# First stage: the f32 convolution split over quarters of the array, context by image, one bank for turned probabilities

**Profile.** How to read it: one execution, slowest core, us unless ns; L and a number is a source line. 1 busy time by engine, 2 the same in 40 slices (tenths; PEclk the granted TensorE clock), 3 DMA queues, 4 the chain that set the end, 5 groups by cost and what they waited for, 6 DMA issues and landing times. The chain is left out here.

```text
span 4896.6 us, 86666 instructions
## 1 busy us (share of the span) xinstructions
PE 4184.2 (85%) x28487; PEld 2989.4 (61%) x28487; DVE 3828.8 (78%) x7647; ACT 2043.5 (42%) x3732; POOL 2181.1 (45%) x1507
## 2 busy tenths in 40 slices
PE   3699988889899888898699999987888878878885
PEld 2577777777777777777577777763333333433331
DVE  4677777777777787787488888874988988988886
ACT  1444444444444444443144444434434434434441
POOL 2444444443444444444000000002888888888887
PEclk9999999999999999999899999997989989988996
DMA  2002133332222333331344444542343343344332
GB/s 55 14 26 51 35 68 68 68 68 65 43 52 46 68 68 68 68 67 42 87 135 136 136 136 136 137 119 39 58 83 71 57 83 71 57 80 74 57 58 43
DMA packets 623376, 354.24 MB, mean 72 GB/s; under 512 B 555168, under 2 KB 583840, under 8 KB 616736
## 3 DMA queue, kind: packets, MB, share of 16 engines
q1 hardware_dynamic: 510112, 323.92, 26.3%
q0 software_dynamic: 112896, 25.74, 6.1%
HBM read 241.46 MB, written 151.46 MB: 80 GB/s over the span
## 5 line engine op out<-in xcount | busy, mean ns | idle before, releaser
L1682 POOL DMA_INDIRECT y_out<-codes_d,code x768 | 1197.1, 1559 | 276.9 <-issue 182.8
L1116 PE MATMUL psum<-lev_hi,mats 112*112 112x448 f32 x2560 | 791.1, 391 | 32.9 <-DVE lev_lo L1231 28.1
L534 POOL TENSOR_TENSOR prob<-prob,top 98x784 f32<-98x784 f32 x256 | 384.6, 1502 | 728.6 <-DVE top L828 728.6
L1497 PE MATMUL psum<-codes,x_s 64*128 64x512 f32 x1536 | 503.5, 736 | 221.1 <-DVE code L1781 216.4
L1116 PEld LDWEIGHTS psum<-lev_hi,mats 112*112 112x112 f32 x2560 | 450.9, 178 | 147.9 <-issue 33.6
L542 POOL TENSOR_TENSOR prob<-prob,inv 98x784 f32<-98x784 f32 x256 | 381.7, 1512 | 350.4 <-DVE inv L849 350.4
L1781 DVE FIND_INDEX8 code<-best,psum 128x8 uint32<-128x512 f32 x784 | 534.6, 690 | 2.1 <-issue 2.1
L1774 DVE MAX8 best<-psum 128x8 f32<-128x512 f32 x784 | 505.1, 685 | 27.1 <-issue 15.8
L659 PE MATMUL psum<-k_heads,q_diag 128*98 128x196 f32 x2048 | 414.2, 348 | 123.2 <-issue 55.5
L597 ACT ACTIVATE prob_t<-psum 98x392 f32<-98x392 f32 x512 | 227.5, 494 | 674.1 <-PE psum L681 674.0
L1116 PE MATMUL psum<-lev_lo,mats 112*112 112x448 f32 x1280 | 497.9, 389 | 0.0
(11 more groups left out here) (188 smaller groups left out, 8466.6 us busy)
## 6 DMA issues: line engine op xcount, KB each, us to landing
bands_d<-parts_d SPq DMA_DIRECT2D x56, 756.0 KB, 10.7
mats<-bands_d SPq DMA_DIRECT2D x128, 245.0 KB
ctx_d<-ctx_t SPq DMA_DIRECT2D x16, 1792.0 KB, 11.1
x_in<-in_x SPq DMA_DIRECT2D x16, 1568.0 KB, 7.4
resid_d<-x SPq DMA_DIRECT2D x16, 1568.0 KB, 5.9
gated_d<-acc SPq DMA_DIRECT2D x64, 392.0 KB, 2.9
x_in<-resid_d SPq DMA_DIRECT2D x16, 1568.0 KB, 6.8
g_in<-gated_d SPq DMA_DIRECT2D x16, 1568.0 KB, 15.1
```

Of the source, the lines that this page charges most:

```text
L534: pool.tensor_tensor(rows[h], rows[h], top[b][:, cols[h]].unsqueeze(2).broadcast_to([2 * TOK, HSC, TOK]), ALU.subtract).then_inc(less_top, 1)
L1116: ins = pe.matmul(bank[NB * l + h][0:RPW, 0:IH * RP], mats[l][b][:, part, o, :], x, start=(o == 0 and n == 0), stop=(o == NMAT[l] - 1 and ...
L1497: pe.matmul(banks[m], x_s[g % 2][p, k, :], codes[p, :], start=True, stop=False)
L1682: pool.indirect_dma_start(dst, None, codes_d, bass.IndirectOffsetOnAxis(ap=code[j % RING][m][:, 0:1], axis=0), compute_op=ALU.add).then_in ...
```

**Old kernel.**

| What | Value |
|---|---|
| Median of three runs | 4899.2 us |
| Profiled execution, its own time and its span | 4898.32 us, 4896.6 us |
| First stage's full iterations, 400 to 2200 us | PE 1606.2 us busy of 1800, DVE 1386.9, ACT 806.5, POOL 746.8 |
| Granted clock there | 0.95 |
| Convolution matmul, 448 columns float32r, start to start at full clock | 0.21 us |
| Waits of DVE for the convolution (L875), 500 to 2100 us | 218.3 us in 67 waits |
| Waits of DVE for scores (L822), same stretch | 102.1 us in 90 waits |
| Score rows of one pair, start to start | 14.1 to 24.7 us, together 141 us |

**Computes.**

```python
x = x + window_attention(_gn(x))      # 7x7 windows, 4 heads
x = x + einsum(conv3x3(_gn(x), kernel) + bias, W)
# third block begins: y = _gn(x) @ Wf + bf, split into q, ctx, gates
# ctx then goes through three gated depthwise convolutions
x = x + focal_modulation(_gn(x))
x = x + nearest_code(_gn(x))          # 512 codes
```

**Change tried.** The convolution becomes plain f32: one unsplit padded input `x_pad` and one 64-column weight for each tap. For two blocks of 7 image rows and two images, four matmuls of 64 x 64 x 392 go each to its own quarter of the array; the second block's results land on the other image's partitions, and VectorE adds each half separately. Four such pairs of blocks replace seven chunks. The products that stand ahead of `qk(R + 2)` are now six or three taps, by the table `CONV_AT`. Context is computed for each image alone, in four groups of seven instead of ten of three, into the convolution's two banks; a group waits until the one before is taken. Turned probabilities use one bank, and scores and transposes alternate by group. The split on ScalarE and GpSimd is gone.

```diff
-        w_conv_hi = sb("w_conv_hi", [128, KS * KS, 128], F32R)
-        w_conv_lo = sb("w_conv_lo", [128, KS * KS, 128], F32R)
-        w_ctx = sb("w_ctx", [128, 2 * C + 2 * NG])
+        w_conv = sb("w_conv", [128, KS * KS, C])
+        w_ctx = sb("w_ctx", [128, C + NG])
...
-            x_hi = sb("x_hi", [128, PADW, PADW], F32R, ctx=ph)
-            x_lo = sb("x_lo", [128, PADW, PADW], F32R, ctx=ph)
+            x_pad = sb("x_pad", [128, PADW, PADW], ctx=ph)
+            conv_parts = sb("conv_parts", [128, WPR, 6], ctx=ph)
...
-            FG = 3
-            NFG = -(-RP // FG)
-            CTX_AHEAD = 5
-
-
-            CONV_AT = {(1, "A"): 0, (2, "A"): 1, (3, "A"): 2, (4, "A"): 3, (4, "B"): 4, (5, "A"): 5, (6, "A"): 6}
-            NPROD = 3 * KS * KS
-            EARLY = 6
-
-            SPLIT_AT = {(1, "mid"): (0, 1), (1, "end"): (2,), (2, "mid"): (3,), (3, "mid"): (4,), (4, "mid"): (5,), (5, "mid"): (6,)}
-
-
-            qkv_bank, score_bank, tail_bank, turn_bank, head_bank = bank[0:2], bank[2:4], bank[4], bank[5:7], bank[7]
-            ctx_bank = (tail_bank, *turn_bank)
+            FG = 7
+            NFG = RP // FG
+            CTX_AHEAD = 2
+            FC = C + NG
+
+
+
+
+            NCONV = WPR // 2
+            CONV_AT = {(1, "A"): (0, 0, 6), (2, "A"): (0, 6, 9), (2, "B"): (1, 0, 3), (3, "A"): (1, 3, 9),
+                       (4, "A"): (2, 0, 6), (5, "A"): (2, 6, 9), (5, "B"): (3, 0, 3), (6, "A"): (3, 3, 9)}
+
+
+            qkv_bank, score_bank, tail_bank, turn_bank, head_bank = bank[0:2], bank[2:4], (bank[4], bank[6]), bank[5], bank[7]
...
+            def conv_rows(p):
+
+                return 2 * WS * p + (p > 0), min(2 * WS * (p + 1) + 1, HW)
...
-                                       turn_bank[g % 2][0:2 * TOK, 0:2 * SC], ACT.Copy).then_inc(t_taken, 1)
+                                       turn_bank[0:2 * TOK, 0:2 * SC], ACT.Copy).then_inc(t_taken, 1)
...
-                        pe.wait_ge(t_taken, 4 * R + g + 1)
+                        pe.wait_ge(t_taken, 4 * R + g + TAKEN0)
                         for e in (0, 1):
                             for hp in (0, 1):
                                 n = 2 * e + hp
-                                ins = pe.transpose(turn_bank[g % 2][0:2 * TOK, 2 * TOK * n:2 * TOK * n + 2 * TOK],
+                                ins = pe.transpose(turn_bank[0:2 * TOK, 2 * TOK * n:2 * TOK * n + 2 * TOK],
...
-                def conv(t, c, lo=0, hi=NPROD):
-
-
-
-                    n = NCH * t + c
+                def conv(t, p, lo=0, hi=KS * KS):
+
+                    n = NCONV * t + p
                     if lo == 0:
                         pe.wait_ge(conv_ready, n + 1)
-                        if c > 0:
+                        if p > 0:
                             pe.wait_ge(conv_taken, n)
-                    for i in range(lo, hi):
-                        tap, part = divmod(i, 3)
+                        elif not isinstance(t, int) or t > 0:
+                            pe.wait_ge(ctx_taken, NFG * t)
+                        pe.sem_inc(passed, 1)
+                    for tap in range(lo, hi):
                         dy, dx = divmod(tap, KS)
-                        w, src = ((w_conv_hi, x_hi), (w_conv_hi, x_lo), (w_conv_lo, x_hi))[part]
-                        ins = pe.matmul(tail_bank[:, 0:CH], w[:, tap, :],
-                                        src[:, CH_ROWS * c + dy:CH_ROWS * c + dy + CH_ROWS, dx:dx + HW],
-                                        start=(i == 0), stop=(i == NPROD - 1))
-                    if hi == NPROD:
+                        for image in (0, 1):
+                            for block in (0, 1):
+                                p_in = slice(C * image, C * image + C)
+                                half = image ^ block
+                                row = WS * (2 * p + block) + dy
+                                ins = pe.matmul(tail_bank[block][C * half:C * half + C, 0:ROWPOS], w_conv[p_in, tap, :],
+                                                x_pad[p_in, row:row + WS, dx:dx + HW],
+                                                start=(tap == 0), stop=(tap == KS * KS - 1))
+                    if hi == KS * KS:
                         ins.then_inc(conv_done, 1)
 
                 def context(t, g):
-
-                    if g >= len(ctx_bank):
-                        pe.wait_ge(ctx_taken, NFG * t + g + 1 - len(ctx_bank))
-                    for j in range(FG * g, min(FG * g + FG, RP)):
+                    if g == 0:
+                        pe.wait_ge(conv_taken, NCONV * (t + 1))
+                    else:
+                        pe.wait_ge(ctx_taken, NFG * t + g)
+                    for j in range(FG * g, FG * g + FG):
                         pe.wait_ge(xn_ready, NCH * t + (RPW * j + RPW - 1) // CH + 1)
-                        ins = pe.matmul(ctx_bank[g % 3][0:RPW, 136 * (j % FG):136 * (j % FG) + 136],
-                                        x_n[:, RPW * j:RPW * j + RPW], w_ctx[:], start=True, stop=True)
+                        pe.sem_inc(passed, 1)
+                        for image in (0, 1):
+                            p = slice(C * image, C * image + C)
+                            ins = pe.matmul(tail_bank[image][0:RPW, FC * (j - FG * g):FC * (j - FG * g) + FC],
+                                            x_n[p, RPW * j:RPW * j + RPW], w_ctx[p, :], start=True, stop=True)
...
-                        if front:
-                            scores(R + 1, (0, 1))
-                        if r == 0 and second_pair:
-                            pe.wait_ge(ctx_taken, NFG * (t - 2) + CTX_AHEAD)
-                        if r == 1 and second_pair:
-                            pe.wait_ge(ctx_taken, NFG * (t - 1))
-                        turn(R, b, (0, 1))
-                        if not (isinstance(R, int) and R == 0):
-                            project(R - 1)
-                        if front:
-                            scores(R + 1, (2, 3))
-                        turn(R, b, (2, 3))
+                        for g in range(4):
+                            if front:
+                                scores(R + 1, (g,))
+                            if g == 2 and not (isinstance(R, int) and R == 0):
+                                project(R - 1)
+                            turn(R, b, (g,))
                         if front:
                             values(R + 1, 1 - b)
                         weigh(R, b)
-                        first, second = (CONV_AT.get((r, place)) if tail else None for place in ("A", "B"))
-                        early = NPROD if second is not None else EARLY
-                        rest = range(CTX_AHEAD, NFG) if r == 0 and second_pair else ()
-                        if first is not None:
-                            conv(t - 1, first, 0, early)
-                        for g in rest[:1]:
+                        if tail and (r, "A") in CONV_AT:
+                            conv(t - 1, *CONV_AT[r, "A"])
+                        for g in range(CTX_AHEAD, NFG) if r == 0 and second_pair else ():
                             context(t - 2, g)
                         if ahead:
                             qk(R + 2, b)
-                        if first is not None and early < NPROD:
-                            conv(t - 1, first, early)
-                        if second is not None:
-                            conv(t - 1, second)
-                        for g in rest[1:]:
-                            context(t - 2, g)
+                        if tail and (r, "B") in CONV_AT:
+                            conv(t - 1, *CONV_AT[r, "B"])
                         if tail and r == WPR - 1:
                             for g in range(NFG if last else CTX_AHEAD):
...
-                def conv_input(t, pieces):
-
-                    for c in pieces:
-                        lo, hi = chunk_rows(c)
-                        v.tensor_scalar(x_n[:, HW * lo:HW * hi], half(x, t, HW * lo, HW * hi), halves[:, 0:1], rstd[:],
-                                        ALU.subtract, ALU.mult).then_inc(conv_in, 1)
-
-                def convolved(t, c):
-                    part = half(x, t, CH * c, CH * c + CH)
-                    v.wait_ge(conv_done, NCH * t + c + 1)
-                    v.scalar_tensor_tensor(part, tail_bank[:, 0:CH], conv_bias[:], part, ALU.add, ALU.add)\
-                     .then_inc(conv_taken, 1)
-
-                def chunk_stats(t, c):
-                    v.wait_ge(conv_taken, NCH * t + c + 1)
-                    v.sem_inc(passed, 1)
-                    v.bn_stats(stats[:, c, :], half(x, t, CH * c, CH * c + CH)).then_inc(conv_stats, 1)
+                def conv_input(t, p):
+                    lo, hi = conv_rows(p)
+                    v.tensor_scalar(x_pad[:, 1 + lo:1 + hi, 1:1 + HW],
+                                    half(x, t, HW * lo, HW * hi).rearrange("p (i j) -> p i j", j=HW),
```

(122 more changed lines are left out.)

**Forecast.** The prediction took a loop through several engines to end each first-stage score row; about +12 us for each of 15 periods, +180, less 12 in the drain, gave 5065 us, shaded to 5050, range 4870 to 5130.

**After the run.** Run time went up by 8.7%.

The changed kernel took 5323.15 us, the median of four runs (5320.07 to 5326.98), beside 4898.72 us before: a ratio of 1.0867, 95% interval 1.0848 to 1.0886, or 424 us more. The profiled execution's span is 5320.6 us.

A forecast was written before the change was run, and what follows sets the result against it.

The forecast's parts named there:

- The side: Whole kernel against the kernel before: slower, chance 0.70; faster 0.25, within 0.2% 0.05.
- the sum of about 12 us for each pair of images: First stage: costs and gains of the eight score rows together, near +12 us for each of 15 periods, +180.
- the four quarters run together, a tap in 0.66 us: Convolution on TensorE: quarters overlap, a tap 0.66 us, a pair's 36 taps 24 us against 39.7 before.
- a row with six taps ahead of q and k takes 17.2 us instead of 14.1 to 14.9: Six taps between weighing and q/k: 2.5 us more in rows 3 and 6; row 4 gains 3, row 1 gains 2.
- the row with the last context groups grows by 6.5 us: Row 0: fourth context group waits for VectorE to take the third; scores start at 82.5 instead of 75.58, 6.5 us more.
- the second pair of blocks, which waits for the emptied banks, adds 4 us to one row and 1 to another: Rows 2 and 5: about 2 us of additions and three taps precede the next scores; +4 us and +1.
- The terms named: Rows 3 and 6 +2.5 us, row 4 -3, row 1 -2, row 0 +6.5, row 2 +4, row 5 +1, row 7 +1.5.
- the end of the stage saves 12 us: The drain of the first stage, where the convolution is shorter: 12 us less.
- The other side: Rival for the first stage: TensorE's load sets the pace, 15 us x 15 off less context's part, 4740 us; faster 0.25.

**Why the prediction missed its size.**

The prediction was 5050 us, in 4870 to 5130; 5323.15 us were measured. The side was right, the size was not: +424 us where +151 were forecast.

The main cause of the slowdown is that TensorE's order puts long work, and waits, in front of the q and k products, from which the next row's scores hang, and leaves it idle behind them, where its clock then falls. With the two places mended, the convolution's taps moved behind q and k and the context projection put back in its old form, the kernel took 4963.7 us, so these places cost 359 of the 424 us, their clock included. The clock's part in all is about 200 us: with the holes filled by useless matmuls and all else left in place, the kernel took 5123.0 us at a granted clock of 0.97, where the changed kernel had 0.81 and the kernel before 0.95. What is left with the two places mended, 65 us, is of the size of what one bank for turned probabilities costs by itself: 88 us in the kernel before.

The failed step is the sum of about 12 us for each pair of images. It priced every matmul at full clock while it added idle time to TensorE, and so had no term for the clock. A pair of images, worked on in eight rows of windows (a period), took 30.1 us longer: 16.3 with the holes filled and the clock at 0.97, and 13.8 more from the fallen clock. As changed, TensorE waited 3.84 us for ScalarE's copy of k, the clock went to half, and scores, transposes and context products after such waits took up to nearly twice their time. The trace of the kernel before had already shown such places. Its clock around an idle stretch of both TensorE and VectorE (stretch and its length, busy us and count of PE, PEld, DVE, ACT, POOL, then granted clock, DMA share, GB/s), and its convolution products behind a wait of 3.66 us (start, us, engine, line):

```profile
1058.00:1060.00 2.00, 0.00 (x0) 0.00 (x0) 0.00 (x0) 0.00 (x0) 0.00 (x0) 0.97 0.75 107
1060.00:1062.00 2.00, 1.95 (x6) 1.77 (x7) 0.29 (x1) 0.00 (x0) 0.00 (x0) 0.50 0.04 10
...
1086.81 0.48 PE L717 MATMUL psum<-x_hi,w_conv_hi 128*128 128x448 f32 x1 [3.66 <-POOL x_lo L524]
...
1087.81 0.57 PE L717 MATMUL psum<-x_hi,w_conv_hi 128*128 128x448 f32 x1
1088.18 0.57 PE L717 MATMUL psum<-x_lo,w_conv_hi 128*128 128x448 f32 x1
```

The clock fell from 0.97 to 0.50, and the products stood 0.37 us apart where they stand 0.21 apart at full clock.

The other steps, one by one:

- That the four quarters run together, a tap in 0.66 us: right. Six taps took 4.18 us, 0.69 a tap.
- That a row with six taps ahead of q and k takes 17.2 us instead of 14.1 to 14.9: right at full clock. With the holes filled, three of the four such rows took 17.4 us and one 17.7; as changed, they took 18.1 to 20.2.
- That the row with the last context groups grows by 6.5 us because a group waits until VectorE has taken the one before: right at full clock, +7.0 (22.5 against 15.5); as changed +10.3. The start times given for it differ by 6.9.
- That the second pair of blocks, which waits for the emptied banks, adds 4 us to one row and 1 to another: right at full clock, +4.4 and +1.2; as changed +7.7 and +1.8.
- The one bank in which scores and transposes alternate had no term. By itself, in the kernel before, it made the period 5.9 us longer, 0.7 us a row. In the rows above it is contained, so that they come out so near is in part luck.
- The terms named add up to 13 us, not 12, against the 16.3.
- That the end of the stage saves 12 us: true only of the last pair's convolution itself, 37.2 us instead of 48.7. The context groups around it, each waiting for VectorE and at half clock, took that back: from the start of the last score row to the end of the kernel it took 1.0 us more.
- The other side, that TensorE's load sets the pace and 15 us a period come off, did not come true. Its 15 us a period alone would have made 4674 us; what the context groups give back of that, up to the 4740 us named, had no term. With two thirds of the convolution's products left out of the kernel before, some 26 us of TensorE's work in each period, that kernel became only 33 us faster, and 25 of them lie in the last pair's convolution, which nothing overlaps. The clock fell there too, to 0.87, and took back a part that was not measured by itself. So less load on TensorE does not make this kernel's rows shorter as they are ordered; what they would take with less load at full clock stays open.

**What to carry to other kernels.**

When a change takes work from the busiest engine, ask first whether that engine's work or a loop through several engines ends each step: leave out a part of the work and see what the time does. The work that goes may have been filling a wait; put what is left into that wait, never ahead of the product that the next step hangs on. And when a sum adds idle time to TensorE, price the matmuls behind it at the clock that the trace grants after such holes.

**What the runs showed of the hardware.**

Added work can make a kernel faster: with over 300 us more of TensorE's time spent in 1800 us of the stage, the whole fell by 200 us, since the granted clock rose from 0.81 to 0.97. Not every wait of TensorE was followed by half clock, and the same wait could be or not. Between 400 and 2200 us, of waits that began at full clock, those of 3.8 us behind the k product in the changed kernel were followed by half clock in 36 of 37 cases. Those of 3.2 us in the kernel with a third of the convolution were in 46 of 54. Those of 2.2 us ahead of the q and k of one row, in the changed kernel with its taps moved behind q and k, were in 4 of 11, and the row took 19.4 us in those four and 16.5 to 16.7 in the others. Four f32 matmuls of 64 x 64 x 392, one on each quarter of the array, took 0.69 us together, about what one matmul of 128 x 128 x 392 takes from its start to the next one's (0.78 us, 1139.38 to 1140.16 in the changed kernel). What the quarters gave had its price in banks and in reading them: a pair of blocks, 784 columns of results, took VectorE 0.63 and 1.26 us in three additions, where a chunk of 448 columns took 0.68, and its two banks left one for the transposes. The Trainium skill, "TensorEngine Tiling (Array Packing)", PSUM Bottleneck, says that tiling speeds up TensorE but not the evacuation; the trace agrees.
